# An eight-core fused rank-mixer and attention kernel: the query and key weights are loaded and multiplied earlier, and the first RMS norm is taken in pieces

## The chip, the cores and the metric

The kernel runs on the 8 NeuronCores of one Trainium2 chip. Each core takes 16 of the 128 sequences; the cores exchange nothing. The metric is the device time of the slowest core, in microseconds.

## What is computed

The reference, cut to what matters, for each core's 16 sequences of 64 tokens with 256 features:

```python
# 1. a rank-8 mixer whose factors depend on the condition
h = gelu(layernorm(cond) @ W1 + b1)
a1, b1_, a2, b2_ = split(h @ W2 + b2, 4)          # each [B, 256, 8]
y = gelu((x @ a1) @ b1_.T)
x1 = (y @ a2) @ b2_.T + x
# 2. attention with RMS norm and FiLM (scale and shift from the condition)
h = film(rmsnorm(x1) * norm1_w, cond, film1)
Q, K, V = h @ q_w + q_b, h @ k_w + k_b, h @ v_w + v_b
x2 = x1 + softmax(Q K.T / 16) V @ proj_w + proj_b
# 3. MLP, 256 to 1024 to 256
h = film(rmsnorm(x2) * norm2_w, cond, film2)
out = x2 + gelu(h @ mlp_w1 + mlp_b1) @ mlp_w2 + mlp_b2
```

## The kernel before

Every engine has its own program, written out by hand, and the engines wait for each other on semaphores; the order of the calls at the end of each block is the order of execution on that engine. Tokens stand in four chunks of 256 (`NCH`, index `c`), features on the partitions in two halves of 128 (`h`, `d` or `k`).

All weights come through one queue, issued by SyncE in the order of its block. `W2` (`cond_w`, 8 MB) streams into the tile `stream` in pieces of 512 KB: `w2c_in[m][k][odd]` signals a piece of the first three quarters, `pairs_in` and `ends_in` those of the last one. Between the first and the second quarter comes `x_t`; behind the last quarter come the first FiLM weights (`film_raw[0]`), the query and key weights (`qk_sb`), the value weights (`vp_in_sb`), then the MLP's and the second FiLM's.

On TensorE `factor(m, k, odd)` and `last_factor(h, k)` multiply a piece when it lands. `a_transpose`, `to_rank`, `order_b`, `from_rank` and `order_half`, `from_rank_half(h)` are the mixer's products. `film_products(0)` makes scale and shift of the first FiLM, `film_transpose(0)` turns them. VectorE's `mixed(c, h)` adds the mixer's product to x, which gives x1. ScalarE's `square(0, c)` squares it; `mean_square(0, c)` on TensorE sums over the partitions with a matrix of ones, for chunk 0 as two products of half the features each, for the others from a row sum that VectorE makes (`square_sum`). `inv_rms` on ScalarE is Ln and Exp. GpSimd's `gain` multiplies x1 by the FiLM scale, VectorE's `norm_film(0, c)` by the inverse root and adds the shift, and `high_h1`, `low_h1` split the result in two fp32r parts.

`score_weights()` multiplies the query weights with the key weights (four products, bank `g_ps`); `g_evacuate()` on ScalarE and `g_low()` on VectorE split the result. `bias_products`, `value_weights` and `bias_transpose` do the same for biases and values; `bias_evacuate()` on VectorE stands between the first and the last of them. `keys(c)` is the first attention product and needs all of this; `values`, `score_products`, `attend` and the MLP (`up`, `down`) follow. ScalarE also splits the MLP weights (`high(n, i)`) ahead of `t_evacuate(0)`, which empties `keys(0)`. `keep_busy(n)` are n matmuls of ones that nobody reads.

A matmul of plain float32 operands shows in the trace as two records (x8 for four matmuls); those of the split fp32r parts show as one.

## Time and profile before

| | |
|---|---|
| time, median of 3 runs | 121.66 us (121.27 to 121.91) |
| the profiled execution's own time | 122.77 us |
| its span on the slowest core | 121.0 us (cores: 119.0 to 121.0) |
| TensorE busy | 104.0 us, 86% |
| VectorE, ScalarE, GpSimd busy | 65.9, 56.4, 12.9 us |
| moved by DMA | 15.17 MB, nearly all in the first 46 us |

The span runs from the first to the last instruction of one core; the time holds what lies around it too. A share of busy time is a mean over stages: up to about 46 us the weights stream in, from about 38 us the engines hand work to each other, and from about 70 us on TensorE runs the MLP without a pause.

### The profile page before, as it was taken

Reading aid. Unit: us, or ns where it says so; the run is one execution under the profiler, and the core shown is the slowest. Engines: PE = TensorE matmul, PEld = TensorE weight load, DVE = VectorE, ACT = ScalarE, POOL = GpSimd, SP = SyncE. Lnnn points to the kernel's source line nnn. Section 1 sums busy time; section 2 is a strip of 40 time slices with the busy share of each in tenths; the row PEclk is TensorE's granted clock in tenths of the full one; section 3 lists DMA queues with packets and bytes.
Section 4 is the critical chain, followed back from the end, with each engine's and each line's share of the span. In section 5 each row is a group of like instructions: output and inputs, shape, how many; then the busy total and the mean of one; then the engine's idle time right before and its main releaser. Section 6 shows DMA issues by size and latency. Waiting matters only on the chain.

```text
span 121.0 us, 2055 instructions; the slowest of 8 cores (119.0 to 121.0 us)
## 1 busy us (share of the span) xinstructions
PE 104.0 (86%) x774; PEld 78.4 (65%) x774; DVE 65.9 (55%) x149; ACT 56.4 (47%) x122; POOL 12.9 (11%) x28
## 2 busy tenths in 40 slices
PE   0049968499889997999999799999999999999890
PEld 0047523144566755999987788788888888888580
DVE  0162011000114789999899999785398468302861
ACT  4052010014622498878887549787993055002400
POOL 7000000000003292000044000240000000000000
PEclk9999999955899999999999999999999999999999
DMA  2999999999999992000000000000000130000004
GB/s 60 291 264 303 316 356 299 340 320 356 322 326 324 324 336 104 5 3 0 5 0 0 0 0 0 5 0 0 0 0 0 50 129 3 0 0 0 0 0 173
DMA packets 4377, 15.17 MB, mean 125 GB/s; under 512 B 504, under 2 KB 776, under 8 KB 3984
## 3 DMA queue, kind: packets, MB, share of 16 engines
q1 hardware_dynamic: 4368, 15.04, 38.8%
q8 instruction: 6, 0.10, 0.3%
q14 instruction: 3, 0.02, 0.1%
HBM read 13.99 MB, written 1.05 MB: 124 GB/s over the span
## 4 chain that ended last, share of the span: by engine, by line
PE 66%; DMA 14%; DVE 9%; SPq 4%; ACT 2%; issue 2%; DVEq 0%
DMA stream<-cond_w 14%; PE ps_q L911 7%; PE ps_q L912 7%; PE ps_q L913 7%; PE ps_c L911 6%; PE ps_c L912 6%; PE ps_c L913 6%; PE ps_c L1106 4%; DVE stream L723 4%; PE ps_q L989 3%; SPq L375 3%; PE ps_c L1153 2%; DVE stream L720 2%; PE ps_q L1003 2%; PE ps_c L1044 2%
## 5 line engine op out<-in xcount | busy, mean ns | idle before, releaser
L554 ACT ACTIVATE x_sb<-ps_q,head_sb 128x512 f32<-128x512 f32 x16 | 11.0, 689 | 16.5 <-PE ps_q L913 16.5
L794 DVE TENSOR_TENSOR gelu_lo<-x_sb,gelu_hi 128x512 fp32r<-128x512 f32 x16 | 11.8, 739 | 3.7 <-ACT x_sb L554 2.9
L911 PE MATMUL ps_c<-gelu_hi,w_hi 128*128 128x512 f32 (+1 forms) x34 | 12.9, 380 | 0.7 <-DVE gelu_lo L794 0.7
L437 POOL TENSOR_TENSOR stream<-stream,film_sb 128x512 f32<-128x512 f32 x8 | 9.6, 1214 | 32.7 <-DVE stream L784 30.4
L911 PE MATMUL ps_q<-h_hi,w_hi 128*128 128x512 f32 x32 | 13.0, 405 | 0.0
L912 PE MATMUL ps_c<-gelu_hi,w_lo 128*128 128x512 f32 (+1 forms) x34 | 12.8, 377 | 0.0
L913 PE MATMUL ps_c<-gelu_lo,w_hi 128*128 128x512 f32 (+1 forms) x34 | 12.8, 377 | 0.0
L912 PE MATMUL ps_q<-h_hi,w_lo 128*128 128x512 f32 x32 | 12.5, 390 | 0.0
L913 PE MATMUL ps_q<-h_lo,w_hi 128*128 128x512 f32 x32 | 12.5, 390 | 0.0
L989 PE MATMUL ps_q<-stream,hid 128*32 128x256 f32 x96 | 9.6, 531 | 2.0 <-DMA stream<-cond_w 2.0
L677 DVE COPY a_sb<-ps_c 128x256 f32<-128x256 f32 x2 | 0.8, 424 | 17.9 <-PE ps_c L1016 17.9
L791 DVE CAST gelu_hi<-x_sb 128x512 fp32r<-128x512 f32 x8 | 3.4, 428 | 9.1 <-ACT x_sb L554 7.6
L911 PEld LDWEIGHTS ps_c<-gelu_hi,w_hi 128*128 128x128 f32 x34 | 6.4, 188 | 2.3 <-DVE gelu_lo L794 1.1
L723 DVE TENSOR_TENSOR stream<-stream,film_sb 128x512 f32<-128x512 f32 x8 | 7.7, 964 | 0.3
L989 PEld LDWEIGHTS ps_q<-stream,hid 128*32 128x32 f32 x96 | 3.1, 138 | 6.8 <-issue 3.5
L720 DVE TENSOR_TENSOR stream<-stream,rstd 128x512 f32<-128x512 f32 x8 | 6.0, 752 | 2.2 <-ACT rstd L512 2.2
L913 PEld LDWEIGHTS ps_c<-gelu_lo,w_hi 128*128 128x128 f32 x34 | 6.4, 188 | 1.2
L912 PEld LDWEIGHTS ps_c<-gelu_hi,w_lo 128*128 128x128 f32 x34 | 6.4, 188 | 1.2
L911 PEld LDWEIGHTS ps_q<-h_hi,w_hi 128*128 128x128 f32 x32 | 6.0, 188 | 1.3
L913 PEld LDWEIGHTS ps_q<-h_lo,w_hi 128*128 128x128 f32 x32 | 6.0, 188 | 1.3
L912 PEld LDWEIGHTS ps_q<-h_hi,w_lo 128*128 128x128 f32 x32 | 6.0, 188 | 1.1
L919 PE MATMUL ps_q<-ident,cond_n 16*128 16x16 f32 x2 | 0.4, 258 | 6.9 <-DVE cond_n L639 6.9
(156 smaller groups left out, 208.2 us busy)
## 6 DMA issues: line engine op xcount, KB each, us to landing
stream<-cond_w SPq DMA_DIRECT2D x15, 512.0 KB, 16.6
stream<-mlp_w SPq DMA_DIRECT2D x2, 1024.0 KB, 19.8
x_sb<-x_t SPq DMA_DIRECT2D x1, 1024.0 KB, 12.6
film_raw<-film SPq DMA_DIRECT2D x2, 512.0 KB, 19.1
out_t<-gz SPq DMA_DIRECT2D x3, 256.0 KB, 2.2
stream<-cond_w SPq DMA_DIRECT2D x2, 256.0 KB, 18.6
qk_sb<-qk_t SPq DMA_DIRECT2D x1, 512.0 KB, 18.7
vp_in_sb<-v_t_proj SPq DMA_DIRECT2D x1, 512.0 KB, 20.2
```

The lines of the kernel that those rows point to most:

```text
L375: sp.dma_start(w2c_sb(m)[:, k, odd].rearrange("p g d -> p (g d)"), w2c_d[m, k, odd]).then_inc(w2c_in[m][k][odd], 16)
L437: pool.tensor_tensor(per_seq(to), per_seq(x1[c]), of_film(f, 0, c), ALU.mult).then_inc(gain_done[f], 1)
L554: act.activation(gelu_f[:, n % UR, :], u_slot[n % UR][:, :], ACT.Gelu, bias=cols["mlp_b1"][:, j:j + 1]).then_inc(gelu_done, 1)
L720: dve.tensor_tensor(h, h, rstd[n][c % 2][:, :].unsqueeze(1).broadcast_to([P, KT, C]), ALU.mult).then_inc(scaled[n], 1)
L723: dve.tensor_tensor(per_seq(h), per_seq(h), of_film(n, 1, c), ALU.add).then_inc(h_done[n], 1)
L791: dve.tensor_copy(gelu_hi[:, n % UR, :], gelu_f[:, n % UR, :]).then_inc(gelu_hi_done, 1)
L794: dve.tensor_tensor(gelu_lo[:, n % UR, :], gelu_f[:, n % UR, :], f32(gelu_hi[:, n % UR, :]), ALU.subtract).then_inc(gelu_lo_done, 1)
L911: pe.matmul(outp, w_hi, r_hi, start=start, stop=False)
L912: pe.matmul(outp, w_lo, r_hi, start=False, stop=False)
L913: return pe.matmul(outp, w_hi, r_lo, start=False, stop=stop)
L989: last = pe.matmul(factor_ps[m][32 * g:32 * g + 32, :], hid[:, k, odd, :], w2c_sb(m)[:, k, odd, g, :], start=False, stop=ends)
L1106: pe.matmul(half(ps_c[c], e), g[:, k, e * P:(e + 1) * P], hi[:, k, :], start=(k == 0 and g is g_hi), stop=False)
```

## The change

- SyncE issues the query and key weights right behind `x_t`, ahead of the second quarter, where they stood behind the first FiLM weights.
- `score_weights()` stands ahead of `factor(1, ...)`, in the bank of `ps_c[1]`; `g_evacuate()` and `g_low()` move ahead with it, and `from_rank()` waits for `g_low()`.
- Five `keep_busy` matmuls are added between the factors.
- `from_rank_half(1)` signals after each chunk, and `mixed(c, 1)` waits for its own chunk alone.
- ScalarE squares chunks 0 and 1 by halves of the features, the first half as soon as `mixed(c, 0)` is done; `mean_square(0, 0)` becomes `mean_square_first()` and `mean_square_second()`, with `film_transpose(0)` between them, in the bank of `ps_q[2]`.

The diff:

```diff
--- before.py
+++ after.py
@@ -206,11 +206,14 @@
         def half(ps, n):
             return ps[:, n * C:(n + 1) * C]
 
-        g_ps, vp_ps = ps_q[2], ps_q[3]
+        g_ps, vp_ps = ps_c[1], ps_q[3]
         bias_rows_ps = ps_q[0][0:3 * P // 4, 0:D]
         bias_ps = ps_q[0][:, D:D + KT * 3 * P // 4].rearrange("p (k b) -> p k b", k=KT)
         const_ps = ps_q[0][:, NV:NV + 1]
         turned_ps = [ps[:, 0:D] for ps in (ps_c[NCH - 1], ps_c[0])]
+        def square_ps(n, c):
+            return ps_q[2][:, 0:C] if (n, c) == (0, 0) else ps_c[c][:, 0:C]
+
         y_ps = ps_c[NCH - 2][:, 0:C]
         ordered_ps = ps_c[NCH - 1][:, 0:D]
         half_ordered_ps = [ps_c[NCH - 1][:, 0:P], ps_q[3][:, 0:P]]
@@ -290,6 +293,7 @@
         gz_done = sem("gz_done")
         x1_half = sem("x1_half_done")
         x1_done = sem("x1_done")
+        sq_half = sem("sq_half_done")
         sq_done = [sem(f"sq{n}_done") for n in range(2)]
         row_done = [sem(f"row{n}_done") for n in range(2)]
         ms_mm = [sem(f"ms{n}_mm") for n in range(2)]
@@ -380,12 +384,12 @@
                             sp.dma_start(b2_sb[:, :, :], b2_d).then_inc(b2_in, 16)
                 if m == 0:
                     sp.dma_start(x_t[:, :, :, :], x_d).then_inc(x_in, 16)
+                    sp.dma_start(qk_sb[:, :, :, :], qk_d).then_inc(qk_in, 16)
             for n in range(3):
                 sp.dma_start(last_rows(n // KT, n % KT), w2c_pairs_d[n]).then_inc(pairs_in[n], 16)
             for odd in range(2):
                 sp.dma_start(last_rows(KT - 1, KT - 1, odd), w2c_ends_d[odd]).then_inc(ends_in[odd], 16)
             sp.dma_start(film_raw[0][:, :, :], film_d[0]).then_inc(film_in[0], 16)
-            sp.dma_start(qk_sb[:, :, :, :], qk_d).then_inc(qk_in, 16)
             sp.dma_start(vp_in_sb[:, :, :, :], vp_d).then_inc(vp_in, 16)
             sp.wait_ge(factor_mm, 1)
             sp.dma_start(w1_raw, w1_d).then_inc(w1_in, 16)
@@ -491,6 +495,14 @@
                 act.wait_ge(z_mm[0], 1)
                 act.activation(flat(gz[c][:, :, :]), ps_c[c][:, :], ACT.Gelu).then_inc(gz_done, 1)
 
+            def first_half_square(c):
+                act.wait_ge(x1_half, c + 1)
+                act.activation(sq[0][c][:, 0, :], x1[c][:, 0, :], ACT.Square).then_inc(sq_half, 1)
+
+            def second_half_square(c):
+                act.wait_ge(x1_done, c + 1)
+                act.activation(sq[0][c][:, 1, :], x1[c][:, 1, :], ACT.Square).then_inc(sq_done[0], 1)
+
             def square(n, c):
                 if n == 0:
                     act.wait_ge(x1_done, c + 1)
@@ -506,7 +518,7 @@
                 act.wait_ge(ms_mm[n], c + 1)
                 if c >= 2:
                     act.wait_ge(scaled[n], c - 1)
-                act.activation(rstd[n][c % 2][:, :], ps_c[c][:, 0:C], ACT.Ln, bias=eps_rms[:, :],
+                act.activation(rstd[n][c % 2][:, :], square_ps(n, c), ACT.Ln, bias=eps_rms[:, :],
                                scale=1.0 / D).then_inc(ln_row[n], 1)
                 act.wait_ge(ln_row[n], c + 1)
                 act.activation(rstd[n][c % 2][:, :], rstd[n][c % 2][:, :], ACT.Exp, scale=-0.5).then_inc(rstd_done[n], 1)
@@ -555,6 +567,7 @@
                                bias=cols["mlp_b1"][:, j:j + 1]).then_inc(gelu_done, 1)
 
             factor_evacuate(0)
+            g_evacuate()
             factor_evacuate(1)
             ordered_evacuate()
             for c in range(NCH):
@@ -564,10 +577,11 @@
             factor_half(0)
             ordered_half(0)
             factor_half(1)
+            first_half_square(0)
             ordered_half(1)
-            square(0, 0)
-            square(0, 1)
-            g_evacuate()
+            first_half_square(1)
+            second_half_square(0)
+            second_half_square(1)
             inv_rms(0, 0)
             square(0, 2)
             square(0, 3)
@@ -701,13 +715,15 @@
 
             def mixed(c, h):
 
-                dve.wait_ge(z_mm[1], h + 1)
+                dve.wait_ge(z_mm[1], h * (c + 1) + 1)
                 dve.wait_ge(x_in, 16)
                 dve.tensor_tensor(x1[c][:, h, :], half(ps_c[c], h), x_t[:, c, h, :],
                                   ALU.add).then_inc((x1_half, x1_done)[h], 1)
 
             def square_sum(n, c):
                 dve.wait_ge(sq_done[n], c + 1)
+                if (n, c) == (0, 1):
+                    dve.wait_ge(sq_half, 2)
                 if c >= BY_HALVES[n] + 2:
                     dve.wait_ge(ms_mm[n], c - 1)
                 s = sq[n][c % 2]
@@ -819,6 +835,7 @@
 
             a_evacuate(0)
             own_rows(0)
+            g_low()
             a_evacuate(1)
             own_rows(1)
             for c in range(NCH):
@@ -830,7 +847,6 @@
             mixed(2, 1)
             mixed(3, 1)
             square_sum(0, 1)
-            g_low()
             norm_film(0, 0)
             bias_evacuate()
             high_h1(0)
@@ -954,7 +970,6 @@
             def score_weights():
 
                 pe.wait_ge(qk_in, 16)
-                pe.wait_ge(factor_out, 3)
                 fused_product(g_ps, wq_t, wk_t, g_mm)
 
             def value_weights():
@@ -1039,6 +1054,7 @@
 
                 pe.wait_ge(b_done, 1)
                 pe.wait_ge(y_done, 1)
+                pe.wait_ge(g_lo_done, 1)
                 for d in range(KT):
                     for c in range(NCH):
                         last = pe.matmul(half(ps_c[c], d), b_sb[0][rows_of(c), d * P:(d + 1) * P], y_sb[0][rows_of(c), :],
@@ -1063,7 +1079,10 @@
                         pe.wait_ge(x1_half, c + 1)
                     last = pe.matmul(half(ps_c[c], h), b_sb[1][rows_of(c), h * P:(h + 1) * P], y_sb[1][rows_of(c), :],
                                      start=True, stop=True)
-                last.then_inc(z_mm[1], 1)
+                    if h == 1:
+                        last.then_inc(z_mm[1], 1)
+                if h == 0:
+                    last.then_inc(z_mm[1], 1)
 
             def film_products(f):
 
@@ -1081,6 +1100,15 @@
             def film_transpose(f):
                 pe.wait_ge(film_rows_out[f], 1)
                 pe.transpose(film_turned_ps[f], film_rows[f][:, :], ident[:, :]).then_inc(film_turned[f], 1)
+
+            def mean_square_first():
+
+                pe.wait_ge(sq_half, 1)
+                pe.matmul(square_ps(0, 0), ones_f[:, :], sq[0][0][:, 0, :], start=True, stop=False)
+
+            def mean_square_second():
+                pe.wait_ge(sq_done[0], 1)
+                pe.matmul(square_ps(0, 0), ones_f[:, :], sq[0][0][:, 1, :], start=False, stop=True).then_inc(ms_mm[0], 1)
 
             def mean_square(n, c):
 
@@ -1118,8 +1146,6 @@
                 if c == 0:
                     pe.wait_ge(fused_step, 4)
                     pe.wait_ge(film_done[0], 1)
-                if c == 1:
-                    pe.wait_ge(g_lo_done, 1)
                 hi, lo = in_pair(h_hi, c), in_pair(h_lo, c)
                 for j in range(TT):
                     if c >= 2:
@@ -1224,18 +1250,22 @@
             a_transpose(0)
             to_rank(0)
             factor_open(2)
+            score_weights()
             for k in range(KT):
                 for odd in range(2):
                     factor(1, k, odd)
+            pe.wait_ge(const_done, 1)
+            keep_busy(2)
             order_b()
             factor(2, 0, 0)
             from_rank()
             factor(2, 0, 1)
+            keep_busy(1)
             factor(2, 1, 0)
             factor_open(3)
             factor(2, 1, 1)
+            keep_busy(2)
             a_transpose(1)
-            pe.wait_ge(const_done, 1)
             keep_busy(2)
             last_factor(0, 0)
             to_rank(1)
@@ -1249,9 +1279,9 @@
             order_half(1)
             film_products(0)
             from_rank_half(1)
+            mean_square_first()
             film_transpose(0)
-            score_weights()
-            mean_square(0, 0)
+            mean_square_second()
             mean_square(0, 1)
             bias_products()
             value_weights()
```

TensorE's order from the second quarter to the end of the third: `stream` are the pieces, `ones_f` the matmuls of `keep_busy`, `qk_sb` those of `score_weights()`. Before:

```order
L930 MATMUL ps_q<-b_sb,sel 128x256
L989 MATMUL ps_q<-stream,hid 32x256 x16
L1036 MATMUL ps_c<-b_rows,chunk_order 128x256
L989 MATMUL ps_q<-stream,hid 32x256 x4
L1044 MATMUL ps_c<-y_sb,b_sb 128x256 x8
L989 MATMUL ps_q<-stream,hid 32x256 x8
L933 MATMUL ps_q<-b_sb,sel 128x128 x2
L989 MATMUL ps_q<-stream,hid 32x256 x4
```

and after:

```order
L946 MATMUL ps_q<-b_sb,sel 128x256
L966 MATMUL ps_c<-qk_sb 128x256 x4
L1004 MATMUL ps_q<-stream,hid 32x256 x16
L1237 MATMUL ps_q<-ones_f 128x128 x2
L1051 MATMUL ps_c<-b_rows,chunk_order 128x256
L1004 MATMUL ps_q<-stream,hid 32x256 x4
L1060 MATMUL ps_c<-y_sb,b_sb 128x256 x8
L1004 MATMUL ps_q<-stream,hid 32x256 x4
L1237 MATMUL ps_q<-ones_f 128x128
L1004 MATMUL ps_q<-stream,hid 32x256 x4
L949 MATMUL ps_q<-b_sb,sel 128x128 x2
L1004 MATMUL ps_q<-stream,hid 32x256 x4
```

The four products of `qk_sb` stand ahead of the second quarter's sixteen, and `keep_busy` stands behind the second quarter and inside and behind the third.

TensorE's order at the end of the mixer: `film_raw` are `film_products(0)`, `y_sb` is `from_rank_half(1)`, `film_rows` the transpose. Before:

```order
L1077 MATMUL ps_q<-film_raw,head_sb 32x128 x8
L1064 MATMUL ps_c<-y_sb,b_sb 128x256 x4
L1083 MATMUL ps_q<-ident,film_rows 128x128
L950 MATMUL ps_q<-qk_sb 128x256 x4
L1092 MATMUL ps_c<-sq_0,ones_f 128x256 x2
L1096 MATMUL ps_c<-row_1,ones_f 128x256
```

and after:

```order
L1096 MATMUL ps_q<-film_raw,head_sb 32x128 x8
L1080 MATMUL ps_c<-y_sb,b_sb 128x256 x4
L1107 MATMUL ps_q<-sq_0,ones_f 128x256
L1102 MATMUL ps_q<-ident,film_rows 128x128
L1111 MATMUL ps_q<-sq_0,ones_f 128x256
L1124 MATMUL ps_c<-row_1,ones_f 128x256
```

`qk_sb` is gone from here, and the two products of squares now stand around the transpose.

SyncE's DMA order from `x_t` to the first MLP weights. Before:

```order
L382 DMA x_sb<-x_t 128x2048
L375 DMA stream<-cond_w 128x1024 x8
L384 DMA stream<-cond_w 128x1024 x3
L386 DMA stream<-cond_w 128x512 x2
L387 DMA film_raw<-film 128x1024
L388 DMA qk_sb<-qk_t 128x1024
L389 DMA vp_in_sb<-v_t_proj 128x1024
```

and after:

```order
L386 DMA x_sb<-x_t 128x2048
L387 DMA qk_sb<-qk_t 128x1024
L379 DMA stream<-cond_w 128x1024 x8
L389 DMA stream<-cond_w 128x1024 x3
L391 DMA stream<-cond_w 128x512 x2
L392 DMA film_raw<-film 128x1024
L393 DMA vp_in_sb<-v_t_proj 128x1024
```

`qk_sb` moved past eight pieces, the last quarter and the FiLM weights; the value weights and all behind them keep their place in bytes.

## Rows read from the trace of the kernel before

**Rows 1.** Spans and mean granted TensorE clock of four of the cores.

```profile
core 1: 120.5 us, clock 1.000
...
core 4: 119.0 us, clock 1.000
...
core 6: 121.0 us, clock 0.972
...
core 7: 121.0 us, clock 0.986
```

**Rows 2.** The page's slices of 3.03 us: granted clock (tenths), DMA rate, core 6.

```profile
PEclk9999999955899999999999999999999999999999
...
GB/s 60 291 264 303 316 356 299 340 320 356 322 326 324 324 336 104 5 3 0 5 0 0 0 0 0 5 0 0 0 0 0 50 129 3 0 0 0 0 0 173
```

**Rows 3.** DMA issues (duration ns, start) and us to landing: L387 cores 6, 1, 4; L393 core 6.

```profile
L387 SPq DMA_DIRECT2D film_raw<-film x1: 1522/1522/1522, 19.0 to 19.0; - x1
...
DMA to landing us min/median/max: 18.5/18.5/18.5
...
L387 SPq DMA_DIRECT2D film_raw<-film x1: 1053/1053/1053, 19.6 to 19.6; - x1
...
DMA to landing us min/median/max: 18.9/18.9/18.9
...
L387 SPq DMA_DIRECT2D film_raw<-film x1: 1057/1057/1057, 19.8 to 19.8; - x1
...
DMA to landing us min/median/max: 17.2/17.2/17.2
...
L393 SPq DMA_DIRECT2D stream<-mlp_w x1: 1518/1518/1518, 28.2 to 28.2; - x1
...
DMA to landing us min/median/max: 20.8/20.8/20.8
```

**Rows 4.** PE's timeline at film_products(0), core 1 then core 4 (start, us, what).

```profile
38.52 0.65 PE L1077 MATMUL ps_q<-film_raw,head_sb 128*32 128x128 f32 x16 [0.99 <-DMA film_raw<-film]
...
37.06 0.64 PE L1077 MATMUL ps_q<-film_raw,head_sb 128*32 128x128 f32 x16
```

**Rows 5.** PE's timeline on core 6 from film_products(0) to keys(0).

```profile
38.91 0.65 PE L1077 MATMUL ps_q<-film_raw,head_sb 128*32 128x128 f32 x16
...
40.13 0.33 PE L1083 MATMUL ps_q<-ident,film_rows 128*128 128x128 f32 x1
...
40.30 1.89 PE L950 MATMUL ps_q<-qk_sb 128*128 128x256 f32 x8
...
42.03 1.03 PE L1092 MATMUL ps_c<-sq,ones_f 128*128 128x256 f32 x4
...
44.58 1.99 PE L950 MATMUL ps_q<-vp_in_sb 128*128 128x256 f32 x8
...
47.19 0.39 PE L980 MATMUL ps_q<-ident,bias_rows 96*128 96x96 f32 x2 [0.62 <-DVE bias_rows L673]
...
48.07 0.39 PE L1106 MATMUL ps_c<-h_hi,g_hi 128*128 128x256 f32 x1
```

**Rows 6.** from_rank() on cores 6 and 4 (timeline); core 4's waits for pieces.

```profile
26.61 2.09 PE L1044 MATMUL ps_c<-y_sb,b_sb 32*128 32x256 f32 x16
...
25.20 1.15 PE L1044 MATMUL ps_c<-y_sb,b_sb 32*128 32x256 f32 x16
...
PE ps_q L989 <- DMA stream<-cond_w: 2.3, 3, 1.0
```

**Rows 7.** VectorE's and GpSimd's timeline on core 6 in that stretch.

```profile
40.27 0.76 DVE L706 TENSOR_TENSOR stream<-ps_c,x_sb 128x256 f32<-128x256 f32 x2 [0.35 <-PE ps_c L1064]
...
42.00 0.90 DVE L714 TENSOR_TENSOR row<-sq 128x256 f32<-128x256 f32 x1
...
44.12 1.23 DVE L720 TENSOR_TENSOR stream<-stream,rstd 128x512 f32<-128x512 f32 x1 [0.57 <-ACT rstd L512]
...
41.57 4.67 POOL L437 TENSOR_TENSOR stream<-stream,film_sb 128x512 f32<-128x512 f32 x4 [2.33 <-DVE film_sb L699]
```

## The prediction, made before the changed kernel ran

> **What bounds the kernel now.** I read the spans of the cores first, because the time is that of the slowest: cores 6 and 7 end at 121.0 us, core 1 at 120.5, core 4 at 119.0, and cores 6 and 7 (core 3 as well) show a mean clock below 1 [rows 1]. Everything behind the first keys product is nearly the same on every core: it starts at 48.07 on core 6 [rows 5], and 72.9 us follow to the end of the span; the same difference is 72.8 to 73.1 on all eight cores. So the kernel is decided by when `keys(0)` starts (called K here), and the cores differ only ahead of it.
>
> Next the slices of the page: TensorE's granted clock and the DMA rate [rows 2]. From the second slice to the fifteenth the transfers never pause; in slices 8 to 15 they move 320 to 356 GB/s, 331 in the mean. All of it is one queue in one order. In slices 9 and 10 the clock of core 6 stands at half, 1.2 of 2.4 GHz.
>
> Then the landing of the first FiLM weights, which is the issue plus the time to landing [rows 3]: 19.0 + 18.5 = 37.5 on core 6, 19.6 + 18.9 = 38.5 on core 1, 19.8 + 17.2 = 37.0 on core 4. Against it stands the start F of `film_products(0)`, which reads them: 38.91 on core 6, so 1.4 late; 38.52 on core 1, with 0.99 us of idle that the landing ended; 37.06 on core 4 [rows 4, 5]. Cores 0, 2 and 3 start 0.0 to 0.1 behind their landing as well, core 5 0.4 and core 7 1.5. Two kinds of core, then: those whose stage ends with the stream, and cores 6 and 7, which were late because their matmuls ran slow. What the low rate costs is seen in `from_rank()`: 2.09 us on core 6 against 1.15 on core 4 for the same 16 [rows 6].
>
> Last the stretch from F to K on core 6, in PE's timeline and in that of its partners [rows 5, 7]. K - F is 9.16 us, and 9.15 to 9.18 on six other cores. In it PE works without a gap until 46.6, with `score_weights()` from 40.30, then waits 0.62 us for `bias_evacuate()`, which stands on VectorE behind `norm_film(0, 0)` (44.12 to 46.7).
>
> **The change part by part.**
>
> *The early query and key load.* 512 KB now stand ahead of every later piece of the second weight matrix and of the first FiLM weights. At 331 GB/s 0.524 MB take 1.58 us, so each of these lands that much later; the value weights and all behind them land when they did, since as many bytes are ahead of them. Nothing pays this back on a core where F follows the landing: F becomes 38.5 + 1.6 = 40.1 on core 1 and 38.6 on core 4. On core 6 the landing becomes 39.1, 0.2 behind the old F. I take 1.6. Bounds: 0.524 MB at the fastest and slowest of those slices, 1.47 and 1.64.
>
> *score_weights() moved.* Eight matmuls (four in the program) of 1.73 us net (40.30 to 42.03) leave the stretch behind F. Ahead they stand behind `factor_open(2)`, at about 19.6, where PE works off the third quarter's pieces as they land (core 4 waited for pieces three times, 2.3 us in all [rows 6]); such waits are now longer by the 1.6, so the work is hidden there. Its price if that cover were gone is 1.7 us in a stage that the stream then bounds anyway. `g_evacuate()` (0.60 on ScalarE) and `g_low()` (0.69 on VectorE) go along; both engines are idle there, and `from_rank()`, which now waits for `g_low()`, needs it several us later. Nothing.
>
> *keep_busy.* Five more of them, ten recorded matmuls of about 0.11 us, in places where PE waits for ScalarE's copies or for the stream: 0 to 0.4 us, hidden by the later landings. What they do for the clock is a rival below.
>
> *Signals by chunk.* `mixed(0, 1)` began at 40.27, that is F + 1.36, behind all four products, 0.64 in all; after the first one it could begin 0.48 earlier, at F + 0.88. `film_evacuate(0)`, 0.29 from F + 0.72, stands ahead of it, so F + 1.05. But VectorE comes next to `make_film(0)`, and the transpose it needs is now behind `mean_square_first()`: 0.44 later than F + 1.22, ready near F + 2.05. Before, it could follow `mixed(1, 1)` at about F + 2.0. `mixed(2, 1)`, `mixed(3, 1)` and `square_sum(0, 1)` then stand where they stood: the last ended at 42.00 + 0.90, F + 3.99, and I expect F + 4.0 to 4.1. Gain nothing.
>
> *The square by halves.* The second half square can end at F + 1.9, its product at F + 2.5, and Ln and Exp, about 0.9 together, give rstd at F + 3.4; before, Exp was what `norm_film(0, 0)` waited for last, to 44.12. `norm_film(0, 0)` can't use all of it: GpSimd's gain starts after `make_film(0)`, at F + 2.66, and takes about 1.05 to F + 3.7 (four take 4.67 [rows 7], 1.17 each), and VectorE is in `square_sum(0, 1)` to F + 4.05. So it starts at F + 4.05 where it was F + 5.21, 1.16 earlier.
>
> *What PE gains of it.* `mean_square(0, 1)` needs the sum at F + 4.05; before it really began when `mean_square(0, 0)` ended, 42.03 + 1.03 = 43.06, F + 4.15. Bias products and value weights follow as before: they ended at 46.57, F + 7.66, and now at F + 7.56. `bias_evacuate()` is then done (F + 4.05 + 2.6 + 0.35 = 7.0), so the 0.62 us of idle ahead of the bias transpose go. From it to K was 0.88. K' = F' + 7.56 + 0.88 = F' + 8.45: a gain of 0.7 us, of the 1.73 removed. Bounds: 0.6, if only the named idle goes; 1.16, if PE could follow VectorE.
>
> *Behind K.* `high(1, 0)` on ScalarE stands ahead of `t_evacuate(0)` and reads the second MLP weights, which land at 28.2 + 20.8 = 49.0 [rows 3]. With K' at 47.5 or later, the keys end at 49.2 or later, and `high(1, 0)` (0.6) at 49.6; `values(0)` covers that on PE. Nothing, 0.4 at most.
>
> *Sum.* Where the stream decides: +1.6 - 0.7 = +0.9. Core 1: 120.5 + 0.9 = 121.4. Core 4: 119.9. Core 6: +0.2 - 0.7 = -0.5, 120.5, if its clock stays up. The slowest goes from 121.0 to 121.4, +0.35. The profiled execution took 122.77 us around its 121.0; it becomes 123.1. The median without profile is 1.1 below that execution, 121.66; I add the same 0.35 and forecast 122.0 us.
>
> **The rivals.**
>
> *Faster: the late cores were clock, and the change heals it.* If core 1's landing at 38.5 is a chance of this one execution, the slowest core is one like 6 or 7 in most. With PE fed between landings it keeps 2.4 GHz, F' is 37.5 + 1.6 = 39.1, K' 47.55, the span 120.4: -0.6, 121.05 us. For it: two of the three cores with a reduced clock are the slowest ones. Against it: core 4, with its 2.3 us of such waits, kept its clock [rows 1, 6], so the fall isn't simply tied to them. It decides when the slowest core's landing is below 38.0. The Trainium skill ("TensorE: Matmul & The Clock Gate", "The HAM clock gate") says that the array stands at half rate by default and that activity releases it. By that rule the added work keeps the clock up and this rival comes true; core 6's half rate in slices 9 and 10, in a stage where PE waits for pieces, agrees; core 4 doesn't show it.
>
> *Slower: the clock still falls.* The waits ahead of a piece are as long as core 4's now, and a fall isn't absorbed, since its whole stage moves with the stream: core 6's own 38.91 would move by 1.6 to 40.5, K' 48.95, span 121.85, +0.85: 122.5 us. It decides as soon as one of eight cores falls. For it: three of eight did. It is what sets cores 6 and 7 now.
>
> *Slower through order on ScalarE.* `first_half_square(0)` (about 0.4, half a square and its start) stands ahead of `ordered_half(1)`, on which `from_rank_half(1)` waits. `film_products(0)` and its landing cover it; if not, +0.4: 122.4 us.
>
> *The stream shift is hidden.* If the stage had slack everywhere as on core 6, the change would give -0.7: 121.0 us. Five cores without slack speak against it.
>
> **How the numbers follow.** No change can be told from one of 0.5%, 0.6 us, here. Chances: my forecast 0.42, healed clock 0.22, clock still falls 0.25, ScalarE's order 0.04, hidden shift 0.07. Of the forecast's share 0.06 lies above +0.6, and of the healed clock's and the hidden shift's 0.03 inside the bound. Faster 0.26, same 0.40, slower 0.34 (0.06 + 0.25 + 0.03). The likeliest case itself runs from 121.6 to 122.5 (shift 1.47 to 1.64, gain 0.6 to 1.16, scatter of the landings); with both clock cases the range is 120.9 to 122.9.
>
> **What would show it.** The FiLM landing about 1.6 later and F within 0.1 of it on most cores; K' - F' near 8.45; no idle of PE ahead of the bias transpose; `norm_film(0, 0)` at F' + 4.05, behind the row sum and not behind Exp; `score_weights()` near 20 us. I am wrong if PE starts `film_products(0)` no later than before on cores 1 and 4, if K' - F' is near 8.0, or if the slowest core is set by its clock.

## The result: 1.1% slower, and outside the forecast range

| | before | after |
|---|---|---|
| time, median (all runs) | 121.66 us (121.27 to 122.66, 7 runs) | 123.05 us (122.75 to 123.53, 7 runs) |
| ratio to before | | 1.0108, interval 1.0070 to 1.0145 |
| the profiled execution's own time | 122.77 us | 122.84 us |
| its slowest core | 121.0 us | 121.1 us |
| DMA total, TensorE busy | 15.17 MB, 104.0 us | the same transfers, 104.4 us |

The forecast was 122.0 us with a range of 120.9 to 122.9; the measured median is 0.15 us above the range and on the side to which it gave 0.34. The two profiled executions alone, 122.77 and 122.84 us, would say that nothing changed. That contradiction is the core of this case and is solved below. Some executions fall into a slower state of the chip, whatever the kernel; the ratios, and the spans in the table of the experiments, are of the others.

The page of the changed kernel, taken on its slowest core, here core 5: its header and two of its rows of slices (3.03 us each):

```profile
span 121.1 us, 2077 instructions; the slowest of 8 cores (119.3 to 121.1 us)
...
PEclk9999999999999959999999999999999999999999
...
GB/s 49 277 286 307 333 300 338 333 334 364 346 334 353 318 332 32 5 0 3 5 0 0 0 0 5 0 0 0 0 0 0 33 141 7 0 0 0 0 0 173
```

Against [rows 2] the DMA rate has not moved, and the transfers still run at the full rate up to the fifteenth slice: they are only in another order. The half clock, in slices 9 and 10 on core 6 of before, stands on this core in the fifteenth, behind the pieces of the second weight matrix and the FiLM weights. The cores of the changed kernel:

```profile
core 0: 120.0 us, clock 1.000
core 1: 120.4 us, clock 0.998
core 2: 120.4 us, clock 0.999
core 3: 119.8 us, clock 0.986
core 4: 119.3 us, clock 0.986
core 5: 121.1 us, clock 0.986
core 6: 119.5 us, clock 1.000
core 7: 119.9 us, clock 0.999
```

Where [rows 1] had two cores at 121.0, there is one at 121.1. The landing of the first FiLM weights (issue plus time to landing), cores 3 and 2:

```profile
L392 SPq DMA_DIRECT2D film_raw<-film x1: 1609/1609/1609, 20.3 to 20.3; - x1
...
DMA to landing us min/median/max: 18.2/18.2/18.2
...
L392 SPq DMA_DIRECT2D film_raw<-film x1: 1205/1205/1205, 19.8 to 19.8; - x1
...
DMA to landing us min/median/max: 17.6/17.6/17.6
```

They land at 38.5 and 37.4; the mean of the eight cores is 38.10, against 37.41 in the profile of before. Then the start F of `film_products(0)` and what follows to K, in PE's timeline on core 0 (start, duration, what; in brackets the idle ahead and its releaser):

```profile
38.60 0.64 PE L1096 MATMUL ps_q<-film_raw,head_sb 128*32 128x128 f32 x16
39.17 0.71 PE L1080 MATMUL ps_c<-y_sb,b_sb 32*128 32x256 f32 x8
39.81 0.70 PE L1107 MATMUL ps_q<-sq,ones_f 128*128 128x256 f32 x2
40.35 0.27 PE L1102 MATMUL ps_q<-ident,film_rows 128*128 128x128 f32 x1
40.83 0.70 PE L1111 MATMUL ps_q<-sq,ones_f 128*128 128x256 f32 x2 [0.21 <-ACT sq L504]
42.75 0.70 PE L1124 MATMUL ps_c<-row,ones_f 128*128 128x256 f32 x2 [1.22 <-DVE row L730]
...
44.37 1.99 PE L966 MATMUL ps_q<-vp_in_sb 128*128 128x256 f32 x8
46.20 0.33 PE L995 MATMUL ps_q<-ident,bias_rows 96*128 96x96 f32 x2
46.46 0.65 PE L1096 MATMUL ps_c<-film_raw,head_sb 128*32 128x128 f32 x16
47.04 0.38 PE L1134 MATMUL ps_c<-h_hi,g_hi 128*128 128x256 f32 x1
```

K - F is 47.04 - 38.60 = 8.44 us, the same to 0.01 on seven of the eight cores. The idle ahead of the bias transpose in [rows 5] is gone, and a new one of 1.22 us stands where `score_weights()` stood, ended by VectorE's row sum. The partners on the same core:

```profile
40.73 0.23 DVE L709 TENSOR_TENSOR film_sb<-ps_q,film_add 128x64 f32<-128x64 f32 x1
...
41.80 0.90 DVE L730 TENSOR_TENSOR row<-sq 128x256 f32<-128x256 f32 x1
42.62 1.53 DVE L736 TENSOR_TENSOR stream<-stream,rstd 128x512 f32<-128x512 f32 x1
...
42.07 0.42 ACT L524 ACTIVATE rstd<-rstd 128x256 f32<-128x256 f32 x1
```

`norm_film(0, 0)` (42.62) starts at F + 4.02, straight behind the row sum; Exp was done at 42.49 and holds nothing any more, as against the 0.57 us of waiting for it in [rows 7]. From K to the end of the span it is 72.8 to 73.0 us on all cores, as before.

Two kinds of core leave this picture. On core 5 the clock fell in the new idle time. Its timeline, and then its activity in windows of 2 us (columns: stretch and length, busy us and records of PE, PEld, DVE, ACT, POOL, then granted clock, DMA share, GB/s):

```profile
38.24 0.64 PE L1096 MATMUL ps_q<-film_raw,head_sb 128*32 128x128 f32 x16
...
42.40 1.09 PE L1124 MATMUL ps_c<-row,ones_f 128*128 128x256 f32 x2 [1.22 <-DVE row L730]
...
45.28 2.32 PE L966 MATMUL ps_q<-vp_in_sb 128*128 128x256 f32 x8
...
48.27 0.39 PE L1134 MATMUL ps_c<-h_hi,g_hi 128*128 128x256 f32 x1
```

```profile
41.00:43.00 2.00, 0.78 (x3) 0.37 (x2) 2.00 (x4) 1.75 (x4) 1.98 (x2) 0.89 0.97 309
43.00:45.00 2.00, 2.00 (x14) 0.58 (x12) 1.97 (x2) 1.23 (x3) 2.00 (x3) 0.50 0.98 360
45.00:47.00 2.00, 2.00 (x9) 1.51 (x7) 1.80 (x4) 0.00 (x0) 1.14 (x1) 0.75 0.24 98
```

PE was busy for 0.78 us of 41 to 43; the granted clock then stands at 0.50 (1.2 GHz) from 43 to 45, and K - F is 10.03 instead of 8.44. This core had nearly the earliest F and became the slowest: without those 1.59 us it would have ended at 119.5.

On core 2 the product put ahead was not hidden:

```profile
17.86 1.94 PE L1044 MATMUL ps_c<-x_sb,a_sb 128*32 128x256 f32 x16 [0.52 <-DVE a_sb L691]
...
20.87 3.78 PE L966 MATMUL ps_c<-qk_sb 128*128 128x256 f32 x8
24.58 1.93 PE L1004 MATMUL ps_q<-stream,hid 128*32 128x256 f32 x32
...
39.11 0.64 PE L1096 MATMUL ps_q<-film_raw,head_sb 128*32 128x128 f32 x16
```

`score_weights()` took 3.78 us there, twice the 1.99 of core 0, and behind it PE runs up to 39.11 with a single idle of 0.40 us, which ends on ScalarE, and never waits for a piece; so F is 1.7 behind the landing at 37.4. Core 1 has the same (product at 21.08, 3.60 us; F 0.84 late). The other six cores start 0.0 to 0.5 behind their landings.

### The profile page after: what moved, and what is told of

It is laid out like the page before. It is cut to its first block, busy times and chain, and to the rows that moved or that the text cites. A ratio compares the mean times of both kernels' runs of the same rounds, so it can differ in the third digit from the quotient of the medians.

```text
span 121.1 us, 2077 instructions; the slowest of 8 cores (119.3 to 121.1 us)
## 1 busy us (share of the span) xinstructions
PE 104.4 (86%) x784; PEld 79.3 (66%) x784; DVE 66.9 (55%) x149; ACT 56.5 (47%) x124; POOL 13.3 (11%) x28
## 2 busy tenths in 40 slices
DMA packets 4377, 15.17 MB, mean 125 GB/s; under 512 B 504, under 2 KB 776, under 8 KB 3984
## 4 chain that ended last, share of the span: by engine, by line
PE 62%; DMA 17%; DVE 9%; SPq 7%; issue 3%; ACT 1%; DVEq 0%
DMA stream<-cond_w 17%; PE ps_q L927 7%; PE ps_q L928 7%; PE ps_q L929 7%; PE ps_c L927 6%; PE ps_c L929 6%; PE ps_c L928 6%; SPq L379 5%; PE ps_c L1134 4%; DVE stream L739 2%; PE ps_c L1124 2%; PE ps_c L1179 2%; PE ps_q L966 2%; PE ps_q L1018 2%; PE ps_c L1164 2%
## 5 line engine op out<-in xcount | busy, mean ns | idle before, releaser
L1004 PE MATMUL ps_q<-stream,hid 128*32 128x256 f32 x96 | 8.1, 469 | 0.8 <-DMA stream<-cond_w 0.8
L562 ACT ACTIVATE gelu_hi<-ps_q,head_sb 128x512 fp32r<-128x512 f32 x8 | 5.5, 691 | 1.3 <-PE ps_c L929 1.2
```

The lines of the kernel that those rows point to most:

```text
L562: act.activation(gelu_hi[:, n % UR, :], u_slot[n % UR][:, :], ACT.Gelu, bias=cols["mlp_b1"][:, j:j + 1]).then_inc(gelu_hi_done, 1)
L1004: last = pe.matmul(factor_ps[m][32 * g:32 * g + 32, :], hid[:, k, odd, :], w2c_sb(m)[:, k, odd, g, :], start=False, stop=ends)
```

## Why the same spans go with a slower kernel

In each execution, profiled or not, the spans of all eight cores are known beside the time. The time is the slowest span plus 1.73 to 1.86 us in every one of them: 122.84 with 121.1, 123.05 with 121.3, 122.75 with 121.0, and before's profiled 122.77 with 121.0. So a profiled execution has the same offset as the others, and the medians can be turned into spans: 123.05 is 121.3, and 121.66 is 119.9. The profiled execution of before, at 121.0, was a slow draw of its kernel; that of after, at 121.1, an ordinary one (its seven slowest spans run from 121.0 to 121.8). Over the later runs the slowest core of before averages 120.3 to 120.6 by call, over 25 executions from 119.7 to 121.7; so [rows 1], with two cores late through a fallen clock, shows the upper part of what before does. The start of the sum should have been 120 to 120.5, not 121.

## The experiments

The theories as they stood: (A) the load put ahead delays the FiLM weights, and with them F, on every core; (B) the matrix product put into the stream costs time there; (C) what the time loses is the clock, through the new idle time or through longer waits; (D) the pieces (chunk signals, squares by halves) bring or cost the difference. The number is the ratio to before with its 95% interval; spans are means of the executions compared, in us. "Low clock" is the share of core records whose mean granted clock is under 0.99.

| kernel | ratio | mean core | slowest core | low clock |
|---|---|---|---|---|
| before, first call | | 119.57 | 120.59 | 0.53 |
| before, second call | | 119.51 | 120.48 | 0.43 |
| before, third call | | 119.28 | 120.27 | 0.40 |
| after | 1.0108 (1.0070 to 1.0145) | 120.13 | 121.31 | 0.29 |
| e1_load_early (first call) | 1.0123 (1.0074 to 1.0172) | 121.38 | 122.10 | 0.94 |
| e2_gap_filled (first) | 1.0126 (1.0081 to 1.0171) | 121.19 | 122.13 | 0.15 |
| e3_pieces_only (first) | 0.9997 (0.9927 to 1.0066) | 119.58 | 120.57 | 0.46 |
| e4_weights_in_gap (first) | 0.9933 (0.9886 to 0.9980) | 119.00 | 119.78 | 0.19 |
| e5_after_again (second) | 1.0081 (1.0028 to 1.0133) | 120.38 | 121.48 | 0.19 |
| e6_late_product (second) | 1.0058 (1.0004 to 1.0113) | 120.46 | 121.20 | 0.69 |
| e7_no_added_fill (second) | 1.0105 (1.0038 to 1.0172) | 120.40 | 121.78 | 0.40 |
| e8_gap_no_fill (second) | 0.9948 (0.9893 to 1.0004) | 119.06 | 119.86 | 0.50 |
| e9_short_fill (third) | 1.0093 (1.0061 to 1.0126) | 120.30 | 121.18 | 0.10 |
| e10_two_loads_early (third) | 1.0220 (1.0169 to 1.0272) | 121.76 | 122.84 | 0.40 |

### e1_load_early: only the load moves

Before, with nothing but the order of the issues changed.

```diff
                     sp.dma_start(x_t[:, :, :, :], x_d).then_inc(x_in, 16)
+                    sp.dma_start(qk_sb[:, :, :, :], qk_d).then_inc(qk_in, 16)
...
             sp.dma_start(film_raw[0][:, :, :], film_d[0]).then_inc(film_in[0], 16)
-            sp.dma_start(qk_sb[:, :, :, :], qk_d).then_inc(qk_in, 16)
```

> The kernel before with one edit: SyncE issues the query and key weights right behind x, ahead of the second quarter. score_weights() and all else stay where they are. Stream theory (512 KB ahead of the weight pieces and of the FiLM weights delay the end of the mixer stage on the cores that follow the landings): the FiLM weights land 0.7 to 1.6 us later, film_products(0) starts as much later, K - F stays 9.16, the time rises by 0.7 to 1.6 us, to 122.4 to 123.3. Clock theory (the loss of the whole change comes from score_weights() on a slow array and from falls of the clock behind it): the load alone costs nothing, 121.7 within 0.3.

Measured: 1.0123. In its profile K - F is 9.15 to 9.16 on every core, as before, and F is 38.5 to 39.3 on seven of them (core 1, with F at 43.45 and a span of 125.4, is left out). The load alone costs 1.2%. It does more than shift: 0.94 of the core records have a low clock, against 0.53 in before. What that looks like on core 4, in PE's timeline:

```profile
20.83 0.64 PE L989 MATMUL ps_q<-stream,hid 128*32 128x256 f32 x8 [0.85 <-DMA stream<-cond_w]
22.34 0.64 PE L989 MATMUL ps_q<-stream,hid 128*32 128x256 f32 x8 [0.87 <-DMA stream<-cond_w]
23.82 1.08 PE L989 MATMUL ps_q<-stream,hid 128*32 128x256 f32 x8 [0.83 <-DMA stream<-cond_w]
...
27.57 2.09 PE L1044 MATMUL ps_c<-y_sb,b_sb 32*128 32x256 f32 x16
```

PE waits for each piece with 0.64 us of work in between, 2.55 us in these three waits against 2.3 in before [rows 6], and `from_rank()` takes 2.09 us, the length that [rows 6] shows on the core with the fallen clock; the granted clock from 26 to 30 is 0.50. (A) holds, and part of (C): with the load ahead of the pieces and nothing added the clock falls on nearly every core. The mean core is 1.81 us slower than before, 0.36 more than the shift of 1.45 worked out below; that the falls make the difference is likely and not shown apart.

### e10_two_loads_early: the dose doubled

The changed kernel, with the value weights (512 KB) moved ahead too.

```diff
                     sp.dma_start(qk_sb[:, :, :, :], qk_d).then_inc(qk_in, 16)
+                    sp.dma_start(vp_in_sb[:, :, :, :], vp_d).then_inc(vp_in, 16)
...
-            sp.dma_start(vp_in_sb[:, :, :, :], vp_d).then_inc(vp_in, 16)
```

> The changed kernel with the value weights (512 KB) loaded early too, right behind the query and key weights. Stream theory: the FiLM weights land another 1.4 to 1.6 us later, near 39.9 in the mean instead of 38.4, K - F stays 8.44 (10.0 where the clock falls), and the time rises by 1.1 to 1.6 us over the changed kernel, ratio to the kernel before 1.017 to 1.024. Rival (the lateness comes from score_weights() and the fill on TensorE, the load has slack): within 0.3 us of the changed kernel.

Measured: 1.0220. The FiLM weights land at 39.7 to 41.6, in the mean 40.7; on core 0 at 21.4 + 19.9 = 41.3:

```profile
L393 SPq DMA_DIRECT2D film_raw<-film x1: 3329/3329/3329, 21.4 to 21.4; - x1
...
DMA to landing us min/median/max: 19.9/19.9/19.9
```

No core starts F more than 0.15 behind its landing, and K - F stays 8.44. The mean of the eight landings is 36.7 to 37.4 in the four profiled kernels that load late (before, e3, e4, e8; together 37.0), 38.1 to 38.7 in the seven that load the query and key weights early (after, e1, e2, e5, e6, e7, e9; together 38.45), and 40.7 here. One load costs 1.45 us, two cost 3.7. (A) is shown by dose, though not in proportion: the expectation had the second load at 1.4 to 1.6, and it cost 2.2. The landings rest on one profiled execution per kernel, whose means scatter by 0.7 us between like kernels; why the second costs more stays open. The product was slow on four of the eight cores here too (3.63 to 3.78 us), and with the landing this late it delays no core.

### e3_pieces_only: the signals and the squares alone

Before with the signals by chunk and the squares by halves, the load and the product at their old places (the product between the two halves' products, in bank `ps_c[0]`).

```diff
             from_rank_half(1)
+            mean_square_first()
             film_transpose(0)
             score_weights()
-            mean_square(0, 0)
+            mean_square_second()
             mean_square(0, 1)
```

> The kernel before with the signals by chunk and the square by halves alone: weights loaded and multiplied in the old order (score_weights() between film_transpose(0) and the second square product, its bank moved), no added keep_busy. If the two small parts matter by themselves: 0.2 to 0.5 us faster than before. If they only open room that score_weights() then fills, as the prediction reads it: the Exp ends no earlier than 0.1 ahead of before, K - F 9.0 to 9.2, 121.7 within 0.3.

Measured: 0.9997, K - F 9.27. On core 0:

```profile
38.88 1.99 PE L966 MATMUL ps_c<-qk_sb 128*128 128x256 f32 x8 [0.25 <-DMA qk_sb<-qk_t]
40.71 0.59 PE L1111 MATMUL ps_q<-sq,ones_f 128*128 128x256 f32 x2
```

The second half's product waits behind `score_weights()`, so what the halves could bring is not used. Only three executions stand behind this ratio, and its interval leaves room for 0.7% either way. No gain from (D) shows as long as the product stands there.

### e4_weights_in_gap: the load at its old place, the product in the gap

The pieces and the added `keep_busy` of the changed kernel, but the old order of the loads, and `score_weights()` where the 1.22 us of idle are. `g_evacuate()` and `g_low()` move behind `square(0, 2)` and `bias_evacuate()`; the product uses the bank of `ps_c[0]` and waits for `x1_done`, and `from_rank()` no longer waits for `g_low()`. The fence leaves these lines out.

```diff
-                    sp.dma_start(qk_sb[:, :, :, :], qk_d).then_inc(qk_in, 16)
...
             sp.dma_start(film_raw[0][:, :, :], film_d[0]).then_inc(film_in[0], 16)
+            sp.dma_start(qk_sb[:, :, :, :], qk_d).then_inc(qk_in, 16)
...
             factor_open(2)
-            score_weights()
...
             mean_square_second()
+            score_weights()
             mean_square(0, 1)
```

(The lines are shown against the changed kernel.)

> A mended version: DMA order as before the change; the pieces of the norm and the added keep_busy as changed; score_weights() behind mean_square_second(), in the 1.2 us in which TensorE would wait for the row sum, its VectorE half behind bias_evacuate(). Stream theory: F goes back to the landing of before, score_weights() costs about 0.5 beyond the gap, K - F is 8.6 to 8.9, so 0.3 to 0.6 us faster than the kernel before, about 121.2. If the loss of the change lay in the pieces or in keep_busy, this one is slower than before too, 122 or more.

Measured: 0.9933, faster than before with an interval that ends below 1. On core 0:

```profile
37.42 0.65 PE L1096 MATMUL ps_q<-film_raw,head_sb 128*32 128x128 f32 x16
...
39.66 0.70 PE L1111 MATMUL ps_q<-sq,ones_f 128*128 128x256 f32 x2 [0.21 <-ACT sq L504]
40.19 1.89 PE L966 MATMUL ps_c<-qk_sb 128*128 128x256 f32 x8
41.92 0.59 PE L1124 MATMUL ps_c<-row,ones_f 128*128 128x256 f32 x2
...
46.10 0.39 PE L1134 MATMUL ps_c<-h_hi,g_hi 128*128 128x256 f32 x1
```

K - F is 8.68 on all cores. The product of 1.73 us net fills the 1.22 of idle and costs 0.24 beyond it (8.68 against 8.44). So of the 0.7 us that the change gains between F and K, 0.5 come from the pieces together with the place of the product, and only 0.24 from having the product earlier, which is all that the early load buys in this stretch, at 1.45 us.

F stands 0.82 behind its landing here (36.6). On this core the pieces of the second quarter run slowly too, without the product among them:

```profile
20.99 3.64 PE L1005 MATMUL ps_q<-stream,hid 128*32 128x256 f32 x32
```

On core 0 of the changed kernel 24 of the same matmuls take 1.50 us. `to_rank(0)` ahead of them takes 1.94 us instead of 1.07, and F is 0.7 to 1.3 late on three of the four cores that show this (0, 1 and 2; not on 6, where the landing is at 39.1).

### e6_late_product: early load, product in the gap

e4 with the early load, nothing else.

```diff
                     sp.dma_start(x_t[:, :, :, :], x_d).then_inc(x_in, 16)
+                    sp.dma_start(qk_sb[:, :, :, :], qk_d).then_inc(qk_in, 16)
...
             sp.dma_start(film_raw[0][:, :, :], film_d[0]).then_inc(film_in[0], 16)
-            sp.dma_start(qk_sb[:, :, :, :], qk_d).then_inc(qk_in, 16)
```

> The changed kernel with the early load kept, but score_weights() taken out of the stream and put behind mean_square_second(), with its copies (as in e4_weights_in_gap). Stream theory alone: F moves with the landing as in the changed kernel, K - F 8.68 instead of 8.44, so 0.2 us slower than the changed kernel. Cold product theory (score_weights() in the stream runs at half rate on the cores that are still slow near 20 us, costs 1.8 us more there and makes TensorE late behind the stream): F within 0.1 of the landing on all cores, the slowest core gains up to 0.8 and loses 0.24, so 0 to 0.6 us faster than the changed kernel.

Measured: 1.0058; K - F 8.68, mean core 120.46, against 120.38 for the changed kernel on the same chip (e5). Against e4 the load costs 1.3% by the ratios and 1.46 us in the mean core (119.00 to 120.46), the size of its shift. Between e6 and e5 the ratios' intervals overlap, so no difference can be told. Part of the expectation missed: F should have stood within 0.1 of the landing on all cores with the product out of the stream, and it is 0.58 to 1.91 late on cores 0, 1, 3, 4 and 7. On those five the granted clock stands at or near half (0.50 to 0.61) at some time between 20 and 30 us; it does on 5 and 6 too, which are not late. In the mean of eight cores F is 0.72 behind the landing in e6, against 0.35 to 0.55 in the five kernels with one early load and the product in the stream (after, e2, e5, e7, e9), 0.44 in before, 0.52 in e4 and 1.14 in e8. So (B), that the product costs time where it stands in the stream, is not shown: single cores are late behind a slow product, and others are as late without it. What it does do is save 0.24 behind F, and the low clock is rarer with it (0.19 against 0.69).

### e5_after_again: the changed kernel once more

The kernel is the changed one as it stands, so there is no edit.

> The changed kernel itself once more, on the same chip as the three beside it, as their common base. Ratio to the kernel before 1.008 to 1.014. In its profile every core has K - F 8.44 or, where the clock falls behind 41 us, more; F stands within 0.1 of the FiLM landing on some cores, and 0.8 to 1.7 behind it on those on which score_weights() ran at the slow rate (3.6 us instead of 2.0).

Measured: 1.0081, mean core +0.87 and slowest core +1.00 against before in the same call. Core 6 has K - F of 10.02 and is the slowest, 121.7. Its windows, with the columns as above:

```profile
41.00:43.00 2.00, 0.70 (x2) 0.30 (x2) 1.96 (x6) 1.51 (x5) 1.35 (x2) 1.00 0.97 330
43.00:45.00 2.00, 1.98 (x11) 0.86 (x14) 1.97 (x2) 1.85 (x4) 2.00 (x2) 0.56 0.94 350
```

The next slowest, core 0 (121.0), is one with the product at 21.47 for 3.78 us and F 2.35 behind its landing. Both kinds of late core of the changed kernel come back.

### e2_gap_filled and e9_short_fill: something to do in the idle time

The changed kernel with 9 (e2) and with 5 (e9) `keep_busy` matmuls in the gap.

```diff
             mean_square_second()
+            keep_busy(9)
             mean_square(0, 1)
```

> The changed kernel with keep_busy(9), eighteen recorded matmuls of about 0.11 us that nobody reads, between mean_square_second() and mean_square(0, 1), where TensorE is idle for 1.22 us on every core of the changed kernel. Clock theory (that gap makes the clock fall on one core in eight, the slowest): no core falls behind 41 us, K - F is 8.4 to 9.3 on all (the fill may overrun the gap by up to 0.8), the slowest core gains, 0.2 to 0.5 us under the changed kernel, if the fill does not overrun. Stream theory: no gain, 0 to +0.8 for the overrun.

> The changed kernel with keep_busy(5), about 1.0 us, in the gap of 1.22 us ahead of mean_square(0, 1); nine of them took 1.75 and overran it by 0.53. If falls of the clock in that gap (K - F 10.03 on one core of eight in each profile of the changed kernel) set the slowest core in a good part of the executions: K - F 8.44 on all cores, 0.1 to 0.4 us faster than the changed kernel, ratio to the kernel before 1.005 to 1.009. If they matter little: 1.008 to 1.011 as the changed kernel.

Measured: 1.0126 and 1.0093. Nine of them are too many, on core 0 of e2:

```profile
41.55 2.17 PE L1237 MATMUL ps_q<-ones_f 128*128 128x128 f32 x18
43.56 0.60 PE L1124 MATMUL ps_c<-row,ones_f 128*128 128x256 f32 x2
```

They put `mean_square(0, 1)` off to F + 4.78 and K - F to 8.97, 0.53 more. Five fit: K - F is 8.44 on all eight cores. None of the 16 profiled core records of the two kernels has the 10.03, where three of 32 have it with the gap left empty (after, e5, e7, and none in e10). Numbers this small don't show that the filling prevents the fall. But the time of e9 is that of the changed kernel within the intervals. Its slowest core ended at 121.2 with its FiLM weights landed at 39.5, its next at 121.1 with the product at 3.78 us. The fall in the gap is real where it strikes, at 1.59 us, but a kernel whose eight profiled cores are all without it is still 0.9% slower than before: it is not what makes the change slower.

### e7_no_added_fill and e8_gap_no_fill: the five `keep_busy` taken out

The changed kernel (e7) and e4 (e8), without the five added ones.

```diff
-            pe.wait_ge(const_done, 1)
-            keep_busy(2)
             order_b()
...
             factor(2, 0, 1)
-            keep_busy(1)
...
             factor(2, 1, 1)
-            keep_busy(2)
             a_transpose(1)
+            pe.wait_ge(const_done, 1)
             keep_busy(2)
```

> The changed kernel without the five added keep_busy. If they hold the clock up: more cores with a mean clock of 0.97 to 0.99, F later than the landing on these, 0.3 to 1 us slower than the changed kernel. If they cost time on cores where TensorE is late: 0 to 0.3 us faster. If neither: same within 0.3.

> e4_weights_in_gap without the five added keep_busy, so old load order and no fill. If keep_busy is a good part of why e4 was 0.7% faster than before: 121.6 or more, clocks of 0.97 to 0.99 on two to five cores as in the kernel before. If its gain comes from K - F (8.68 instead of 9.16) alone: as fast as e4, ratio to the kernel before 0.993 to 0.997.

Measured: 1.0105 and 0.9948, with low clock in 0.40 and 0.50 of the core records where it was 0.19 with them. The mean core moves by 0.02 and 0.06 us. With them the low clock is rarer, and within these intervals that brings nothing that can be told.

## Why the prediction missed, step by step

**The failed step: the sum's "The slowest goes from 121.0 to 121.4, +0.35", and with it "The median without profile is 1.1 below that execution".** The 121.4 was close: the slowest core averages 121.3 over the seven executions of the changed kernel and 121.1 in the profiled one. Part of that is luck. I had worked it out for core 1, decided by the stream, which ended at 120.4; the slowest of the profiled execution was core 5, through its fallen clock, which is one of the signs of being wrong that I had named. The 121.0 was no typical start. I took the 1.1 us between the profiled execution and the median for the price of profiling, and it was scatter between executions: cores 6 and 7 had been late through a fallen clock. Had I added the profile's own offset, 122.77 - 121.0 = 1.77, to 121.4, I would have had 123.1, and the median is 123.05. The change of a core that the stream decides, +1.6 - 0.7 = +0.9, was in the text; measured are +0.87 in the mean core and +1.00 in the slowest (e5), and it is this term that belonged on the median. It would have given 122.6. Of the measured +1.39 that leaves 0.5 open: the first call's median of before is low (a slowest core of 119.9, against 120.3 to 120.6 in the later calls), and the interval of the ratio reaches down to +0.85. The +0.9 itself is met partly by luck: the shift and the gain as measured give 1.45 - 0.72 = +0.73, and the rest is cores that are late for other reasons, the fall in the gap among them.

**The stream shift, +1.6 (1.47 to 1.64).** Right in mechanism, a little large: +1.45 by the kernels' means, just under the lower bound, and +0.7 only between the two profiles shown (37.41 to 38.10), because landings scatter by 2 us between the cores of one execution.

**K' - F' = 8.45.** Right: 8.44. So are the parts that decide it: `norm_film(0, 0)` at F + 4.02 for F + 4.05, behind the row sum and not behind Exp; no idle ahead of the bias transpose. Exp itself ended at F + 3.89 where I had F + 3.4; the row sum hid that, with 0.1 us to spare. I had the transpose of the FiLM rows ready near F + 2.05; VectorE used it at F + 2.13. What I left unsaid is that PE would stand idle for 1.22 us in place of the product. That space could have held the product without the early load, as e4 shows.

**"Nothing" for `score_weights()` in the stream.** Too low on single cores, and in the mean not shown to be wrong. I took its length from where it ran at full rate. At 19 to 22 us it takes 3.5 to 3.8 us instead of 1.99 on 21 of the 40 cores profiled in after, e2, e5, e7 and e9, and where it is slow and starts later than 20.6 us it mostly pushes F behind the landing, by up to 2.35 us. The sign was already in before: on some of its cores `to_rank(0)`, which stands just ahead, takes 1.94 us instead of 1.07. But e4 has the same `to_rank(0)`, and late cores behind it, without the product there, and e6 has five late cores without it: how much of the delay is the product's can't be told from these runs.

**The rival "the change heals it"** (121.05 us) came true in its premise and not in its result. The share of low clocks falls from 0.43 to 0.19 (e5), and the slowest core is not faster: a core of before with a low clock averages 119.95 us and another 119.17 (second call), so healing is worth 0.8 us on a core at most, if the clock is all that the two kinds differ in, and the shift takes that back.

**The rival "the clock still falls"** (122.5 us) named a fall ahead of F. What came is a fall in a new place, the gap, at 1.59 us on three of the 32 profiled cores that leave it empty.

**The order on ScalarE** cost nothing that shows: on cores 0, 3, 6 and 7 of the changed kernel F is within 0.1 of the landing (I had expected that of most cores, and it is four of eight). **The hidden shift** did not happen either: the mean F of the eight cores went from 37.85 to 38.56 in the two profiles, cores 6 and 7 alone not starting later than before.

## A version that beats both

e4 keeps the pieces, drops the early load and fills PE's idle time with the product that was there before: 0.9933 (0.9886 to 0.9980) of before, 121.41 us against 122.32 on the same chip, and 0.9933 / 1.0108 = 0.983 of the changed kernel by the two ratios, though those two never ran in one call. What stays open: how much of the changed kernel's loss, beyond the shift, is the slow product and how much the fall in the gap (e5, e6 and e9 lie within each other's intervals), and what sets the slow rate near 20 us on some cores and not on others. Nor is it shown how much of e4's gain is the 0.48 us between F and K and how much the cores' clock: e8, without the fillers, has 0.9948 with an interval that just reaches 1.

## What to carry to other kernels

When one queue is busy without a pause and something waits at its end, a load put ahead costs about what its bytes take at the rate of the queue, or more, as the two doses did here: ask first whether the work it feeds could fill idle time at its old place. Where the time is the slowest of eight cores, don't take one profiled execution's slowest core as the start of the sum: get the offset between span and time from the execution itself, apply it to the median as well, and see which kind of core decides at the median. A term called "nothing, hidden" needs the duration at the place where the work goes to, not where it comes from.

## What the runs showed of the hardware

The product near 20 us is slow in two ways. On 8 of the 21 cores it starts before 19.7, `to_rank(0)` ahead of it takes 1.07 us, the granted clock reads 0.50 from 20 to 22, and F is at most 0.46 behind the landing. On the other 13 it starts after 20.6, `to_rank(0)` was slow already (1.94 us), and the granted clock reads 1.00 from 18 to 24; the cores that are late behind a slow product are among these.

So the granted clock of the records does not show every slow stretch, and the share of low clocks counts only the ones it shows. On core 2 of the changed kernel `score_weights()` takes 3.78 us from 20.87, 1.9 times its length elsewhere, as long as a halved clock would make it, while the window around it reads 1.00:

```profile
20.00:22.00 2.00, 2.00 (x5) 1.17 (x6) 0.29 (x1) 0.00 (x0) 0.00 (x0) 1.00 0.97 338
22.00:24.00 2.00, 2.00 (x6) 1.58 (x5) 0.00 (x0) 0.00 (x0) 0.00 (x0) 1.00 0.98 338
```

The Trainium skill ("TensorE: Matmul & The Clock Gate", "Seeing it yourself") warns that the clock events in a trace have been unreliable on trn2; this row beside the duration is in line with that, though no run here proves that it was the clock.

Ahead of the falls in the gap stood 1.22 us of idle in a stretch where PE was busy 0.70 to 0.78 of 2 us. The fall came on three of 32 cores with that same idle, on none of 16 with the gap filled, and cost 1.59 us each time. The share of low clocks is highest where PE has least to do between the pieces: 0.94 of the core records with the load ahead and nothing added, 0.69 with fillers, 0.19 with the product there as well.
